# Matmuls of zeros ahead of six early pieces of TensorE's work and inside two bias folds

### Which function is being tuned?

```
x: (8, 1024, 128)                                  # one sequence per core
x = x + 0.5 * ffn(layernorm(x))
x = x + causal_attention(layernorm(x))             # one head, width 128
x = x + 0.5 * ffn(layernorm(x))

def ffn(x):                                        # two layers, weights per layer
    h = shift_token(x)
    q, k, v = split(h @ wqkv)                      # 128 -> 3 * 512, 8 heads of 64
    q, k = l2norm(q) * qs, l2norm(k) * ks; rotary(q, k)
    x = x + local_attention(q, k, v) @ wo          # window 64, looks one window back
    h = layernorm(shift_token(x)) * lg + lb
    a, g = split(h @ w1 + b1)                      # 128 -> 2 * 341
    return x + (a * gelu(g)) @ w2 + b2
```

### What does the change do?

The change adds 27 matmuls of zeros (128 x 128 by 128 x 512, bf16) in six calls of `keep_warm`, and in each of the two bias folds five matmuls of zeros of 504 columns, into the columns 8 to 511 of the bank of which the fold writes columns 0 to 5. The folds now also wait until the zeros are set. Nothing else changes.

```diff
         def fold_b1(l):
             b = BANK["B1", l]
+            on.wait_ge(zeroed, 1)
             on.wait_ge(w1_in, 16)
...
                 ins = pe.matmul(PS[0:HS[j], b, n:n + 1], raw_w1[:, l, col:col + HS[j]], COLS[:, l, 7:8], start=True,
                                 stop=True)
+                if n < 5:
+                    pe.matmul(PS[:, b, 8:512], ZEROS[:, 0:128], ZEROS[:, 0:504], start=True, stop=True)
             ins.then_inc(b1_mm, 1)
...
         turn_ln(1)
         project(0, 1, Q)
+        keep_warm("Q0", 1, 6)
         project(1, 0, Q)
...
         fold_b1(0)
         fold_b1(1)
         turn_ln(2)
+        keep_warm("TQ0", 0, 5)
         turn(0, 0, Q)
...
         scores(0, 0)
         turn(0, 1, Q)
+        keep_warm("S2", 0, 5)
         scores(0, 1)
         project(2, 0, Q)
         project(2, 0, K)
+        keep_warm("V0", 1, 2)
         project(1, 0, V)
         a_turn_w()
         turn(1, 0, Q)
         turn_p(0, 0)
         a_merge()
         turn(1, 0, K)
+        keep_warm("S0", 1, 3)
         scores(1, 0)
         turn_p(0, 1)
+        keep_warm("TK1", 1, 6)
         turn(1, 1, K)
```

### Where does the old version spend its time?

The page is one execution under the profiler, slowest core; times in us unless marked ns, Lnnn a source line. Parts: engine busy times, 40 slices in busy tenths (PEclk is TensorE's granted clock), DMA queues, the critical chain, the costliest instruction groups (busy, mean ns, idle before and its releaser), DMA issues.

```text
span 378.9 us, 10703 instructions; the slowest of 8 cores (377.2 to 380.2 us)
## 1 busy us (share of the span) xinstructions
PE 349.2 (92%) x3818; PEld 286.1 (76%) x3819; DVE 283.8 (75%) x712; ACT 329.4 (87%) x1022; POOL 274.1 (72%) x340
## 2 busy tenths in 40 slices
PE   6688799989999999999999999999999999989865
PEld 2366677868788878889878788888788788677755
DVE  3899868968488968497999947799968578773453
ACT  4658999999999999799798889989999998999621
POOL 3899999999758895942358775699999857696200
PEclk9969999999999999999999999999999999999986
DMA  6911113101012011110003010030011012030001
GB/s 166 312 40 44 30 29 99 30 1 29 18 28 57 3 31 29 29 30 1 2 0 72 3 29 3 2 82 4 3 29 43 3 29 58 1 86 16 2 0 42
DMA packets 9188, 14.36 MB, mean 38 GB/s; under 512 B 1328, under 2 KB 4016, under 8 KB 9136
## 3 DMA queue, kind: packets, MB, share of 16 engines
q1 hardware_dynamic: 9136, 13.69, 14.5%
HBM read 5.30 MB, written 0.52 MB: 15 GB/s over the span
## 4 chain that ended last, share of the span: by engine, by line
PE 39%; ACT 31%; DVE 11%; issue 8%; POOL 7%; DMA 2%; SPq 1%; ACTq 0%; DVEq 0%; POOLq 0%
ACT P L2103 13%; PE PS L535 5%; PE PS L548 4%; PE PS L520 3%; PE PS L605 3%; ACT SQ L2060 3%; DVE SS L1271 3%; POOL P L2781 2%; PE PS L584 2%; PE PS L486 2%; PE PS L510 2%; PE PS L466 2%; ACT PT L2110 2%; ACT L2030 2%; POOL T L2749 2%
## 5 line engine op out<-in xcount | busy, mean ns | idle before, releaser
L2103 ACT ACTIVATE P<-PS,MX 128x128 f32<-128x128 f32 x256 | 94.2, 439 | 0.7 <-DVE MX L1305 0.5
L2749 POOL TENSOR_TENSOR T<-T,SIN 128x512 f32<-128x512 f32 x64 | 82.3, 1291 | 12.9 <-DVE SIN L1289 7.3
L2781 POOL TENSOR_TENSOR P<-P,RI 128x512 f32<-128x512 f32 x64 | 66.4, 1046 | 19.6 <-DVE RI L1311 19.5
L2103 ACT ACTIVATION_READ_ACCUMULATOR P<-PS,MX 128x1 f32 x256 | 69.1, 278 | 0.0
L2771 POOL TENSOR_TENSOR T<-T,RN 128x512 f32<-128x512 f32 x64 | 66.3, 1054 | 1.0
L1305 DVE TENSOR_REDUCE MX<-PS 128x4 f32<-128x512 f32 x64 | 43.0, 681 | 18.2 <-PE PS L510 18.0
L466 PE MATMUL PS<-WH,YH 128*128 128x512 f32 x96 | 44.7, 466 | 5.9 <-POOL YL L2742 3.0
L1289 DVE TENSOR_TENSOR SIN<-PS,TAB 128x512 f32<-128x512 f32 x64 | 43.2, 681 | 5.4 <-ACT SQ L2060 2.6
L2060 ACT ACTIVATE SQ<-PS 128x512 f32<-128x512 f32 x64 | 42.1, 679 | 5.6 <-PE PS L468 4.4
L1271 DVE TENSOR_REDUCE SS<-SQ 128x8 f32<-128x512 f32 x64 | 42.4, 675 | 5.8 <-ACT SQ L2060 5.7
L1279 DVE TENSOR_TENSOR T<-PS,TAB 128x512 f32<-128x512 f32 x64 | 43.0, 678 | 1.6 <-PE PS L486 0.8
(11 more groups left out here) (132 smaller groups left out, 835.4 us busy)
## 6 DMA issues: line engine op xcount, KB each, us to landing
VP<-VP SPq DMA_DIRECT2D x60, 128.0 KB, 2.3
ROWS<-in_L_ffn_wqkv_dram SPq DMA_DIRECT2D x3, 256.0 KB, 6.7
ROWS<-in_table_dram SPq DMA_DIRECT2D x2, 384.0 KB, 9.5
ROWS<-in_L_ffn_wqkv_dram SPq DMA_DIRECT2D x1, 768.0 KB, 11.2
ROWS<-in_w_dram SPq DMA_DIRECT2D x1, 682.0 KB, 11.9
X<-in_L_attn_x_dram SPq DMA_DIRECT2D x4, 128.0 KB, 7.3
WO<-in_wo_dram SPq DMA_DIRECT2D x1, 512.0 KB, 10.6
out_dram<-X SPq DMA_DIRECT2D x4, 128.0 KB, 1.8
```

The source lines that it names most:

```text
L2103: ins = act.activation(P[:, g, p, :], PS[:, b, 128 * p:128 * p + 128], ACT.Exp, bias=MX[:, g, p:p + 1], accum_out=SM[:, g, p:p + 1])
L2749: pool.tensor_tensor(T1[:, k, :], T1[:, k, :], SIN[:, x, :], ALU.add).then_inc(added[x], 1)
L2781: pool.tensor_tensor(P[:, g], P[:, g], RI[:, g, :].unsqueeze(2).broadcast_to([128, NPAIR, 128]), ALU.mult).then_inc(p_scaled, 1)
```

### How fast was the old version?

| what | value |
|---|---|
| time, median of 3 | 382.13 us (381.78 to 382.46) |
| the profiled execution's own time | 382.67 us |
| spans of the 8 cores in it | 377.2 to 380.2 us |
| busy: TensorE / ScalarE / VectorE / GpSimd | 92% / 87% / 75% / 72% of the span |
| mean granted TensorE clock | 0.98 on six cores (0.977 and 0.988 on the others) |
| granted clock, 10 to 14 / 22 to 26 / 26 to 30 / 30 to 60 us | 0.50 / 0.82 / 0.75 / 1.00 |
| GpSimd busy, 40 to 60 us | 20.00 of 20 us |
| TensorE idle before: project(1, 0, Q) / turn(0, 0, Q) / scores(0, 1) | 1.65 / 1.30 / 1.41 us |
| TensorE idle before: project(1, 0, V) / scores(1, 0) / turn(1, 1, K) | 0.40 / 0.68 / 1.37 us |

### Faster or slower?

About level: a run takes 0.26% less time than it did.

The kernel with the zeros takes 381.33 us (median of 20 runs, 380.29 to 381.96 us), the one before 382.39 us. The ratio of the two is 0.9974, with a 95% interval of 0.9965 to 0.9984: about 1.0 us faster, where no change was forecast. The profiled execution took 381.85 us, its cores' spans lie between 378.0 and 379.5 us (before 377.2 to 380.2 us), and their mean granted clocks are 0.989 or 0.995 (before 0.977 to 0.988).

What follows compares the result with a forecast made beforehand. The prediction took VectorE, then GpSimd, to bound the start (14 to 62 us), with TensorE dense from 80 us. About 8.5 us of added matmuls, mostly in gaps, netted to no change: 382.3 us, within 381.0 to 383.5.

Steps and rivals of the forecast that it cites:

- a few tenths lost, a few given back: Whole kernel: small losses and gains of the added zeros nearly cancel, giving 382.3 us, no change; chance within 0.2% 0.49.
- a mean grant of 0.75 from 26 to 30 us: Start of the kernel: TensorE runs partly at the lower clock there, while GpSimd and VectorE are nearly fully busy.
- The way to faster: Scores come forward more than counted through the higher clock from 25 to 28 us: about 381.2 us; chance of faster 0.24.
- TensorE is off the path from 14 to 62 us: The chain of waits there is nearly all VectorE, then GpSimd; TensorE enters it only behind.
- Late by 1.3 to 1.8 us at the first turn of Q: Added fold and turn zeros, 2.6 to 3.1 us, against this turn's 1.30 us wait: it starts 1.3 to 1.8 us late.
- 1.5 to 2.0 us: Bias folds: ten added matmuls, partly hidden under weight loads, add this to the folds' 2.55 us.
- the higher clock gives back 1.1 us up to ScalarE's restart: Up to the end of the projection ScalarE waits for, the raised clock recovers about 1.1 us of the lateness.
- 0.2 to 0.6 us later: ScalarE resumes this much later after its wait for the projection; TensorE is level by 29.7 us, where scores begin.
- GpSimd should absorb most: Zeros before V and scores of chunk 1 add 0.5 and 0.7 us; GpSimd, busy with other work, should absorb most.

### Why was the prediction wrong?

The forecast was 382.3 us and no change; measured were 381.33 us against 382.39 us.

**Main cause.** The 1.0 us has two parts. The first is shown: 0.4 us lie outside the spans of the cores (the run's time less its longest span: 2.14 against 2.52 us), and a longer program of TensorE brings them whatever the clock does, since five matmuls of zeros behind its last piece, with the dip still there, bring them too (2.16 us). The dip is TensorE's stretch at 1.2 GHz between 22 and 30 us in the kernel before. The second part is 0.6 us in the longest span (379.22 against 379.80 us). It needs a start in which TensorE keeps 2.4 GHz on every core, and the five matmuls of zeros ahead of scores(0, 1) decide that: with these alone taken out, the kernel took 382.39 us (ratio 1.0003), its longest span was 380.22 us, and four cores ran at 1.2 GHz for a part of the time from 32 to 37 us, where steps 1 to 3, from ScalarE's logarithm in step 1 to that in step 3, took 36.0 us in place of 34.15. The zeros inside the folds, ahead of project(1, 0, Q) and of the first turn of Q, together with these five and without those ahead of project(1, 0, V), scores(1, 0) and turn(1, 1, K), give the whole gain (381.28 us, ratio 0.9966).

What isn't shown is how much of the 0.6 us the clock gives against the kernel before. In the profile of that kernel the dip cost nothing at step 3 on any core (33.86 to 33.90 us for steps 1 to 3), while VectorE's small clamp of the row norms in step 0 took 1.1 to 1.3 us in place of 0.2 to 0.3 on four cores and made them 0.9 us late at step 1. In the 32 cores of four kernels without zeros inside the folds and ahead of project(1, 0, Q) and the first turn of Q (one of them with another instruction for the clamp), the dip cost four cores 0.7 to 0.9 us and the clamp seven others 0.9 us. The gain needs both to stay away; the zeros remove the dip, and why the clamp was short on all eight cores with them isn't known. With five matmuls of zeros behind everything, which touch neither, the longest span came out 0.5 us shorter than before too.

**The step that failed: the sum, "a few tenths lost, a few given back".** Its entries came from one core, and two were missing. The prediction took the dip from core 1, with a mean grant of 0.75 from 26 to 30 us, and found that it cost little. That is right for that core: cores with grants from 0.6 to 0.95 there need 33.9 to 34.0 us for steps 1 to 3. But the time is that of the slowest of eight cores, another one from run to run, and the sum had no term for what holds up the slowest one: 0.7 to 0.9 us by a dip with a grant of 0.50 to 0.56 (35.05 us on one core in place of 34.15, with only the last four groups of zeros in), or 0.9 us by the clamp. The other missing term is the time outside the spans, which fell by 0.4 us. One core of one execution shows neither; all eight of it would have shown the clamp, and not the price of the dip, which was hidden behind it.

**The way to faster was put down to scores that come forward (381.2 us).** They did, and it gave nothing by itself; that 381.2 lies close to the measured 381.33 is luck. Counted from the start of project(1, 0, Q), scores(0, 0) moved from 12.49 us (29.73 less 17.24) to 11.54 us (28.44 less 16.90), but the next logarithm only from 14.71 to 14.74 us. VectorE was busy 4.00 of 4 us and its clamp of step 1 took 1.11 us. The prediction's reading that TensorE is off the path from 14 to 62 us holds at 2.4 GHz; at 1.2 GHz between 32 and 37 us it doesn't.

**Late by 1.3 to 1.8 us at the first turn of Q.** It was 0.42 us (24.53 less 17.24 against 24.61 less 16.90). The ten matmuls in the folds cost 1.3 us and not 1.5 to 2.0 us, at 3.71 us against 2.41 us from first fold to the next piece, and the folds began 0.50 us earlier (20.40 less 17.24 against 19.56 less 16.90). That the higher clock gives back 1.1 us up to ScalarE's restart was right (from the start of that turn, 2.43 us before the change and 1.33 us after). So ScalarE resumed 0.68 us earlier (26.96 less 17.24 against 25.94 less 16.90), not 0.2 to 0.6 us later; 1.3 to 1.8 less 1.1 would have been 0.2 to 0.7.

**"GpSimd should absorb most" of the parts that wait for their bank.** These are the zeros ahead of project(1, 0, V), scores(1, 0) and turn(1, 1, K). The mechanism was right and the size close. Scores(1, 0) came 0.88 us later and turn(1, 1, K) 1.27 us later, the latter more than counted, since its zeros also had to wait for their bank, up to 43.39 us. Of this 0.27 us reached step 3 (34.17 against 33.90 us), on every core. It is the price that the gain is net of.

**Nothing was said of where the dip goes when the gaps ahead of it are filled.** The Trainium skill ("TensorE: Matmul & The Clock Gate", What's actually happening) says that the gate follows how busy TensorE has recently been. The traces agree: with the zeros ahead of scores(0, 1) left out, these scores ran after 2.38 us of idle time at the lower level (1.97 us for 1.07), and with the zeros in that gap at the upper. With the zeros in the folds alone the dip moved behind 31 us on five cores and the kernel was no faster (382.98 us, ratio 1.0007).

**What stays open.** The kernel with the zeros was not run with another instruction in place of the clamp of step 0, so the shares of dip and clamp in the 0.6 us stay open. The clamp took over 1 us on 8 of 32 cores in the profiles of four kernels without zeros ahead of project(1, 0, Q), and on 1 of 32 in those of four with them. It costs 0.9 us up to the next logarithm, and with another instruction in its place the kernel before took 381.74 us (ratio 0.9986) and had a longest span of 379.34 us, almost that of the whole change. The zeros start behind the last piece of TensorE that this clamp needs (14.74 and 14.98 us on core 0), and one core had the long clamp all the same, so I hold the difference for chance of the first loads; this was not tried.

### What carries over to other kernels?

Filling idle gaps of TensorE with zeros paid here only where the early gaps were covered without a hole: a part of them moved the low clock to the next gap, where it cost more (0 to 0.9 us at 22 to 30 us, 0.7 to 3.0 us behind 31 us). Give such zeros a bank that is free when the gap begins; those that wait for the event that ends the gap only add their length. With eight cores, read a stretch on each of them, and in more than one execution, before a cost is called small: one delay can hide another. And measure a control in which matmuls of zeros stand where nothing waits for them; here five alone gave a ratio of 0.9977.

### What did the runs show that was not expected?

- The time outside the spans hangs on TensorE's program: 2.5 us for the kernel before and the one with only VectorE's instruction changed, 2.08 to 2.28 us for seven with more matmuls of zeros, also with five that stand behind everything (2.16 us).
- Two neighbouring instructions of VectorE and GpSimd can cost 1 us by their phase: a clamp of 128x32 took 0.27 us when it began 0.2 us before the end of an addition of GpSimd (18.39 us, the next addition at 18.58 us) and 1.30 us when it began with the next one (18.91 and 18.89 us).
- Step 1's clamp took 0.93 to 1.03 us before and 1.06 to 1.12 us after, but 0.18 us on the four cores of before on which step 0's was long: of the 1.2 us lost there 0.3 us came back by the next logarithm.
- The clock falls once more near the end, and the change leaves that as it is. From the logarithm of step 15 to the end of the span it takes 48.0 to 48.1 us on three cores before and 49.0 to 50.0 us on five; after, 48.1 us on two and 49.1 to 49.4 us on six, which ran at 1.2 GHz from about 367 to 374 us.
